# Memory layer: output products in float32r parts, spread over the next token tile

## What was changed

- `dense_out` works with parts in float32r: ScalarE copies each chunk of `g` (four of its 32 rows of slots) into a high part `gh`, GpSimd subtracts it from `g` into the low part `gl`. `key_out` is cut into a high and a low part in DRAM by GpSimd during the experts. For each of 32 rows there are two products: the high part of `g` times high and low `key_out` side by side (512 columns), and the low part of `g` times high `key_out` (256 columns).
- The high part of `key_out` stays in SBUF; the low part (4 MB) is read from DRAM anew for every tile, in eight chunks of 512 KB into a ring of two.
- `dense_out` of a tile runs in the next tile's step, two chunks after each quarter of its `dense_in`; `finish` adds two halves and comes at the end of the next step. The last tile's eight chunks follow the loop.
- VectorE's `select` is split around the third `weigh`; the second y table is multiplied in place.
- The loads of token tiles go from GpSimd's queue to SyncE's.

```diff
+class Turn:
+    def __init__(self, h, s):
+        self.h, self.s, self.n = h, s, 2 * h + s
+    def by(self, d):
+        s = (self.s + d) % 2
+        return Turn(self.h + (d + self.s - s) // 2, s)
...
-                for e in range(2, E):
+                piece_in, piece_out = t["piece_in"], t["piece_out"]
+                n0, late = len(t["pieces"]), len(t["late_pieces"])
+                mine = Own(pool, t["pool_own"], start=t["pool_own_to_here"])
+                def piece_from(j):
+                    pool.dma_start(raw[:, j % 2, :], t["late_pieces"][j]).then_inc(piece_in, 16)
+                def cut_piece(j):
+                    pool.wait_ge(piece_in, 16 * (n0 + j + 1))
+                    pool.wait_ge(piece_out, 32 * (n0 + j))
+                    gate(pool, t["gate"])
+                    mine.then(nc.gpsimd.tensor_copy(high[:, j % 2, :], raw[:, j % 2, :]))
+                    mine.then(nc.gpsimd.tensor_tensor(raw[:, j % 2, :], raw[:, j % 2, :], high[:, j % 2, :], ALU.subtract))
+                    pool.dma_start(t["cut_dram"][0, n0 + j], high[:, j % 2, :].bitcast(F32)).then_inc(piece_out, 16)
+                    pool.dma_start(t["cut_dram"][1, n0 + j], raw[:, j % 2, :]).then_inc(piece_out, 16)
+                    if j + 1 < late:
+                        piece_from(j + 1)
+                piece_from(0)
+                for j in range(late):
+                    if j % 5 or not 0 < j // 5 < 3:
+                        cut_piece(j)
+                        continue
+                    e = 1 + j // 5
                     pool.wait_ge(spent, e - 1)
                     if e > 2:
                         pool.wait_ge(w_late, 64 * (e - 2))
                     load(pool, e, w_late)
+                    cut_piece(j)
+                pool.wait_ge(piece_out, 32 * (n0 + late))
...
     with Stage(nc, "mt") as st:
-        key_in, key_out = st.sb("key_in", [P, KC, YH, P]), st.sb("key_out", [P, YH, D])
+        LRING = 2
+        key_in, key_out = st.sb("key_in", [P, KC, YH, P]), st.sb("key_out", [P, YH + LRING * YB, D], F32R)
+        gh, gl = st.sb("gh", [P, LRING, YB, P], F32R), st.sb("gl", [P, LRING, YB, P], F32R)
         iota_m, iota_t = st.sb("iota_m", [P, P], F16), st.sb("iota_t", [P, TOP, 2 * MH], F16)
         iota_y = st.sb("iota_y", [P, 2 * YH], F16)
...
         picks, picksT = st.sb("picks", [P, 2, QN, SEL], F16), st.sb("picksT", [P, QN, HT, RUN], F16)
-        hot_m, hot_y, hot_w = (st.sb("hot_m", [P, 2, HT, P], F16), st.sb("hot_y", [P, HT, 2 * YH], F16),
-                               st.sb("hot_w", [P, 2, WP, HT, 2 * YH], F16))
+        hot_m, hot_w = st.sb("hot_m", [P, 2, HT, P], F16), st.sb("hot_w", [P, 2, WP, HT, 2 * YH], F16)
         g = st.sb("g", [P, 2, YH, P])
         ps_c, ps_d = st.ps("psc", [P, CRING, 2, 512]), st.ps("psd", [P, 2, 512])
...
             first()
-            with eng.Fori(0, NT // 2 - 1) as i:
-                for off in range(2):
-                    step(i, off, 2)
-            for off in range(2):
-                step(NT // 2 - 1, off, 1 - off)
+            step(Turn(0, 0), 3, False)
+            with eng.Fori(0, NT // 2 - 2) as i:
+                for off in (1, 2):
+                    step(Turn(i + off // 2, off % 2), 3, True)
+            for n in range(NT - 3, NT):
+                step(Turn(n // 2, n % 2), NT - 1 - n, True)
+            last(Turn(NT // 2 - 1, 1))
+        def chunk_of(a, c):
+            return (a.by(-1), c) if c < ND else (a, c - ND)
...
+                def low_load(c):
+                    y = YH + c % LRING * YB
+                    sp.dma_start(key_out[:, y:y + YB, :].bitcast(F32).rearrange("p y d -> p (y d)").rearrange("p (c n) -> p c n", n=512),
+                                 t["cut_dram"][1, n0 + c * YB // 2:n0 + (c + 1) * YB // 2].rearrange("c p n -> p c n"))\
+                        .then_inc(low_in[c % LRING], 16)
...
+                def step(a, ahead, behind):
+                    for c in range(ND):
+                        if behind:
+                            sp.wait_ge(u_part, (a.n - 1) * ND + c + 1)
+                            low_load((c + LRING) % ND)
+                        if ahead == 3 and c == ND - 3:
+                            xl_load(a.by(3))
+                    if behind:
+                        out(a.by(-1))
+                        if ahead:
+                            sp.wait_ge(o_stored[1 - a.s], 16 * (a.by(-1).h + 1) + 1)
+                            xr_load(a.by(1))
...
+                def low_part(a, c):
+                    pool.wait_ge(high_out, a.n * ND + c + 1)
+                    nc.gpsimd.tensor_tensor(gl[:, c % LRING, :, :], g[:, a.s, c * YB:(c + 1) * YB, :], gh[:, c % LRING, :, :],
+                                            ALU.subtract).then_inc(low_out, 1)
...
+                def step(a, ahead, behind):
+                    if ahead >= 2:
+                        token_rows(a.by(2))
+                    for c in range(2, ND + 2):
+                        if behind or c >= ND:
+                            low_part(*chunk_of(a, c))
...
-                def dense_out(i, off):
-                    n = 2 * i + off
-                    pe.wait_ge(w_out, 2 * (n + 1) * NB + 2 * CRING)
-                    pe.wait_ge(final, n + 1)
-                    for y in range(YH):
-                        ins = nc.tensor.matmul(ps_u[:, 0:D], g[:, off % 2, y, :], key_out[:, y, :],
-                                               start=y == 0, stop=y == YH - 1)
-                    ins.then_inc(u_mm, 1)
+                def dense_out(n, c):
+                    if c == 0:
+                        pe.wait_ge(final, n + 1)
+                    pe.wait_ge(low_in[c % LRING], 16 * (n * (ND // LRING) + c // LRING + 1))
+                    pe.wait_ge(low_out, n * ND + c + 1)
+                    for y in range(c * YB, (c + 1) * YB):
+                        at = YH + c % LRING * YB + y % YB
+                        nc.tensor.matmul(ps_u[:, 0:2 * D], gh[:, c % LRING, y % YB, :], key_out[:, y:at + 1:at - y, :],
+                                         start=y == 0, stop=False)
+                        ins = nc.tensor.matmul(ps_u[:, 0:D], gl[:, c % LRING, y % YB, :], key_out[:, y, :],
+                                               start=False, stop=y == YH - 1)
+                    ins.then_inc(u_part, 1)
...
-                def step(i, off, ahead):
+                        dense_in(Turn(0, 0), j)
+                def step(a, ahead, behind):
                     for tb in range(NB):
-                        if ahead == 2 and tb < 2:
-                            half_scores(i, off + 2, tb)
-                        scatter(i, off, tb)
+                        if ahead >= 2 and tb == 1:
+                            half_scores(a.by(2), 0)
+                        scatter(a, tb)
+                        if ahead >= 2 and tb == 1:
+                            half_scores(a.by(2), 1)
                         if ahead:
                             if tb == 0:
-                                turn_picks(i, off + 1, ahead - 1)
-                            for j in range(tb * ND // NB, (tb + 1) * ND // NB):
-                                dense_in(i, off + 1, j)
-                    dense_out(i, off)
-                steps(pe, first, step)
+                                turn_picks(a.by(1))
+                            for j in (2 * tb, 2 * tb + 1):
+                                dense_in(a.by(1), j)
+                        if behind:
+                            for c in (2 * tb, 2 * tb + 1):
+                                dense_out(a.by(-1).n, c)
...
+                def high_part(a, c, reused=True):
+                    n, s = a.n, a.s
+                    if c == 0:
+                        act.wait_ge(w_out, 2 * (n + 1) * NB + 2 * CRING)
+                    if reused:
+                        act.wait_ge(u_part, n * ND + c - LRING + 1)
+                    nc.scalar.activation(gh[:, c % LRING, :, :], g[:, s, c * YB:(c + 1) * YB, :], ACT.Copy).then_inc(high_out, 1)
...
-                def step(i, off, ahead):
-                    for j in range(ND):
-                        if ahead == 2 and j % 2 == 0 and j < 4:
-                            scores_out(i, off + 2, j // 2)
+                        gelu(Turn(0, 0), j, False)
+                    exps(1)
+                def step(a, ahead, behind):
+                    for tb in range(NB):
+                        if ahead and tb == 0:
+                            picks_out(a.by(1).n)
+                        if ahead >= 2 and tb == 1:
+                            for c in range(2):
+                                scores_out(a.by(2).n, c)
                         if ahead:
-                            if j == 0:
-                                picks_out(i, off + 1)
-                            gelu(i, off + 1, j)
-                    if ahead == 2:
-                        exps(i, off + 2)
-                steps(act, first, step)
```

(197 more changed lines are left out.)

117 lines of the change are left out of this document (48 added, 69 removed).

## What the kernel has to compute

```python
def _L1_ffn_ref(inputs, gamma, beta, w_q, keys, key_in, key_out):
    ...
    sim = jnp.einsum('pbnhd,hkpd->pbnhk', q, keys)
    s, i = jax.lax.top_k(sim, k)
    ...
    scores, pk = jax.lax.top_k(all_scores, k)
    idx = jnp.take_along_axis(all_idx, pk, axis=-1)
    w_down = key_in[idx]
    w_up = key_out[idx]
    o = jnp.einsum('bnd,bnhkd->bnhk', inputs, w_down)
    o = jax.nn.gelu(o, approximate=False) * jax.nn.softmax(scores, axis=-1)
    return jnp.einsum('bnhk,bnhkd->bnd', o, w_up)
```

## Where the time went without the edit

| | |
|---|---|
| time, median of 3 runs | 3409.44 us (3408.6 to 3409.83) |
| the profiled execution: its own time, its span | 3405.54 us, 3403.9 us |
| memory stage, 2400 to 2700 us: busy TensorE, VectorE, ScalarE, GpSimd | 300.0, 264.2, 80.7, 16.4 us |
| 2500 to 2788 us: VectorE waits for `scatter`, `dense_out`, picks | 15.1, 7.8, 4.5 us |
| GpSimd, subtraction of 128x512 float32 (L826, experts' weights) | 1266 ns each |
| wide attention, 2000.02 to 2012.38 us | GpSimd sums eight 128x512 tiles; `aw_xn` on VectorE at 2008.66 us falls into it |
| VectorE per tile: one-hots 2 x 2288 + 2292 + 4 x 1217 ns, `finish` | 11.7 us, 0.48 us |
| DMA in the memory stage | 10 to 11 GB/s, share 0.03 |

### Profiler output for the unedited kernel

The page is one execution under the profiler, slowest core; times in us unless marked ns, Lnnn a source line. Parts: engine busy times, 40 slices in busy tenths (PEclk is TensorE's granted clock), DMA queues, the critical chain, the costliest instruction groups (busy, mean ns, idle before and its releaser), DMA issues. The chain is left out here.

```text
span 3403.9 us, 63024 instructions
## 1 busy us (share of the span) xinstructions
PE 3250.0 (95%) x22044; PEld 1939.7 (57%) x22044; DVE 2549.3 (75%) x5651; ACT 1654.6 (49%) x3034; POOL 583.2 (17%) x706
## 2 busy tenths in 40 slices
PE   9988999999999999769979999969999999999999
PEld 5652222222222222359954454458888988988888
DVE  5557889888898989263336655488888888888885
ACT  5534888888888888515534434222222222222221
POOL 0023232222323221130015333100000000000000
PEclk9987999999999999879989999989999999999999
DMA  7687767677776763144212222130000000000000
GB/s 282 238 246 92 122 124 127 118 132 119 131 124 126 125 97 64 61 176 154 87 54 71 80 80 82 38 122 13 9 11 12 9 11 12 11 11 11 11 12 7
DMA packets 157066, 290.29 MB, mean 85 GB/s; under 512 B 25512, under 2 KB 97040, under 8 KB 156368
## 3 DMA queue, kind: packets, MB, share of 16 engines
q1 hardware_dynamic: 131728, 218.29, 30.3%
q0 software_dynamic: 20144, 64.77, 5.6%
q10 hardware_dynamic: 5008, 5.00, 0.5%
HBM read 187.16 MB, written 100.41 MB: 84 GB/s over the span
## 5 line engine op out<-in xcount | busy, mean ns | idle before, releaser
L731 DVE TENSOR_REDUCE at_pmax<-at_psm 128x2 f32<-128x1024 f32 (+1 forms) x832 | 945.0, 1179 | 134.1 <-PE at_psm L559 129.4
L668 ACT ACTIVATE ring<-at_pss 128x512 f32<-128x512 f32 (+1 forms) x1664 | 895.3, 595 | 206.3 <-PE at_pss L583 203.1
L583 PE MATMUL at_pss<-at_qs,at_ks 99*128 99x512 bf16 (+1 forms) x1664 | 513.7, 387 | 17.0 <-issue 9.8
L1970 PE MATMUL mt_psd<-mt_xl,mt_key_in 128*128 128x128 f32 x4096 | 491.2, 279 | 4.5 <-DMA mt_key_out<-m_out 4.5
L1970 PEld LDWEIGHTS mt_psd<-mt_xl,mt_key_in 128*128 128x128 f32 x4096 | 469.8, 193 | 5.9 <-DMA mt_key_out<-m_out 4.6
L1996 PE MATMUL mt_psu<-mt_key_out,mt_g 128*128 128x256 f32 x2048 | 447.4, 379 | 1.3 <-DVE mt_g L2208 1.3
L591 PE MATMUL at_pso<-ring,at_vw 128*32 128x512 f32 (+1 forms) x3328 | 445.8, 608 | 0.0
L1996 PEld LDWEIGHTS mt_psu<-mt_key_out,mt_g 128*128 128x128 f32 x2048 | 386.7, 190 | 52.6 <-DVE mt_g L2208 1.4
L583 PEld LDWEIGHTS at_pss<-at_qs,at_ks 99*128 99x128 bf16 (+1 forms) x1664 | 116.4, 98 | 494.7 <-ACT ring L668 430.2
L2058 ACT ACTIVATE mt_g<-mt_psd 128x512 f32<-128x512 f32 x256 | 152.9, 598 | 353.5 <-PE mt_psd L1970 353.1
L557 PE MATMUL at_psm<-at_ks,at_qs 64*128 64x512 bf16 (+1 forms) x1024 | 272.2, 344 | 11.3 <-DVE at_pmax L731 9.6
(11 more groups left out here) (254 smaller groups left out, 4293.3 us busy)
## 6 DMA issues: line engine op xcount, KB each, us to landing
at_ks<-k_dram SPq DMA_DIRECT2D x192, 200.1 KB, 6.6
k_dram<-pj_kp SPq DMA_DIRECT2D x24, 800.5 KB, 5.5
xs_dram<-at_qf POOLq DMA_DIRECT2D x68, 256.0 KB, 3.0
v_dram<-pj_v SPq DMA_DIRECT2D x8, 1664.0 KB, 6.6
at_vd<-v_dram SPq DMA_DIRECT2D x32, 416.0 KB, 10.4
wide_ctxT<-ctxT SPq DMA_DIRECT2D x8, 1601.0 KB, 7.0
at_kh<-k_dram SPq DMA_DIRECT2D x124, 100.1 KB, 5.4
at_qs<-q_dram SPq DMA_DIRECT2D x192, 64.0 KB, 6.8
```

Of the source, the lines that this page charges most:

```text
L583: nc.tensor.matmul(ps_s[0:r, score_slot(u, n), :], ks[:, g, j, kt * P:kt * P + r], qs[:, g, j, :], start=True, stop=True).then_inc(s_mm, 1)
L668: nc.scalar.activation(pr[0:r, (NST * g + n) % PRING, :], ps_s[0:r, score_slot(u, n), :], ACT.Exp, scale=SCALE).then_inc(expd, 1)
L731: nc.vector.tensor_reduce(heads, found, AX.X, ALU.max).then_inc(m_red, 1)
L1970: ins = nc.tensor.matmul(ps_d[:, j % 2, y * P:y * P + P], key_in[:, k, j * YB + y, :], xl[:, s, k, :], start=k == 0, stop=k == KC - 1)
```

## Measured

The edit cost 4.8% of the run time.

The changed kernel takes 3571.26 us (median of 4 runs, 3570.25 to 3571.94) against 3409.02 us: 1.0477 times as long, 95% interval 1.0459 to 1.0495. The forecast was 3373 us. The profiled execution took 3571.58 us, its span is 3569.4 us.

A forecast was written before the change was run, and what follows sets the result against it. TensorE sets the memory stage's time: its step falls from 35.97 to 33.3 us, VectorE nearly level at 32.8; about 2 us delay makes 34.8. 37 us saved in 32 steps, about 5 given back: 3373 us, within 3325 to 3425.

The forecast's parts named there:

- The products: `dense_out` in the memory stage: 348 ns per row instead of 432, 11.1 us in all, TensorE's step 33.3 us.
- The contention: Memory stage: eight new GpSimd subtractions of some 1.27 us per step slow VectorE beside them; a step of 34.8 us.
- The delay on VectorE: VectorE's one-hots, some 12 us of a step, read SBUF twice and are slowed beside GpSimd: about 2 us.
- strongest way to the other side: Every GpSimd subtraction holds up VectorE for most of its length: step about 37 us, kernel near 3440 us; slower 0.16.
- The ends: Last tile gives back about 5 us waiting for loads; cutting `key_out` costs a few us, less than the shorter fill returns.
- The loads: Low part of `key_out`, 4 MB per step at about 120 GB/s: DMA has room, moving 10 GB/s before the change.

## Review

### Why the prediction was wrong

**The main cause.** GpSimd scales each tile's token rows for the score products. In the changed kernel these two small instructions stand in its queue behind two of the new subtractions, and so they begin while VectorE builds its one-hots. VectorE holds them off: both together take 7.07 us in place of 0.9 to 1.3 us, and end 0.24 us after the last one-hot. TensorE, which sets the step, waits 4.4 us for them and then gets a granted clock of 0.50, so that the next 4.45 us of work (its length with the scaling moved ahead) take 7.36 us. The step went from 35.97 to 40.92 us, 149 us in 30 steps of the 162 us lost. Without these 4.4 + 2.9 us it would be 33.6 us, close to the 33.3 us forecast for TensorE alone. With GpSimd's scaling moved one step earlier, ahead of those two subtractions, and nothing else changed, the time came down from 3571.3 to 3448.6 us; with the scaling on ScalarE, at a later point of the step, it was 3441.0 us (one run). With the scaling left in its place and the eight subtractions replaced by a plain copy on ScalarE, which is not the true rest, the two scalings took 0.9 us and the kernel 3378.2 us (one run).

**The products: right.** The forecast was 348 ns for each of the 32 rows in place of 432 ns, and a TensorE step of 33.3 us. In the changed kernel's trace one row's 512-column product mostly starts 340 to 360 ns after that of the row before, with a 256-column product between; the first of eight rows takes about 430 ns. With GpSimd idle (the scaling and a copy in place of the subtractions on ScalarE) the step is 34.18 us, of which TensorE waits 0.73 us (13.2 us in 18 steps): 33.4 us of work.

**The contention: the step that failed.** The prediction saw that GpSimd's subtractions and VectorE's one-hots slow each other, but reckoned one direction only: "I expect about 2 us of such delay, a step of 34.8 us", all of it on VectorE. It left out what else stood in GpSimd's queue, and for whom. Before the change the scaling fell into VectorE's search, where the two took about 1.25 us and TensorE waited for none in the steps, so it looked free. The other direction cost 4.4 us of waiting and 2.9 us of slow clock in each step, more than the 2.7 us that the products gave. The trace of the kernel before had a sign of it. In the wide attention one of GpSimd's sums, whose median is 1.27 us, took 2.46 us while VectorE was at an instruction of its own on two tiles:

```profile
2004.29 2.46 POOL L1775 TENSOR_TENSOR aw_total<-aw_total,aw_sT 128x512 f32<-128x512 f32 x1
2004.34 1.27 DVE L1637 SCALAR_TENSOR_TENSOR x_rows<-aw_y,opened_sb,x_rows 128x1024 f32<-128x1024 f32 x1
```

**The delay on VectorE: right in kind, too small.** With the scaling moved ahead, the one-hots took 14.7 us of a step instead of 11.7 us, so the delay was 3.0 us, not 2. VectorE was then busy 288 of 300 us, 35.1 us of a step of 36.56 us, and the kernel was 1.2% slower than before. With the scaling on ScalarE and the subtractions replaced by a copy there as well, the one-hots fell back to 2.29 and 1.22 us and the time from 3441.0 to 3381.3 us. So without the failed step the change would still have lost: both runs in which GpSimd subtracts and TensorE does not wait for the scaling took 3441 to 3449 us. The 2 us rested on two means, 1100 and 515 ns, that each mix two cases: in the same trace the 20 `aw_xn` normalisations beside GpSimd's sums took 1.04 to 1.49 us, the eight others 0.41 us.

The prediction's strongest way to the other side, a step of about 37 us and 3440 us, has nearly these numbers, but not this way. It let every subtraction hold up VectorE for most of its length; 3.0 us is under a third of eight subtractions of 1.27 us. The rest of the 36.56 us lies elsewhere: to TensorE's 33.4 us of work come 2.0 us of waits for VectorE's picks and, as an estimate, 1.1 us of lower clock (granted 0.97 on average). That the numbers meet is in part luck.

**The ends: too hopeful.** About 5 us were forecast for the last tile, a few us for the cutting of `key_out`, and a fill (the first steps of the memory stage) that returns more than the cutting costs. The cutting is as small as forecast: the first `dense_in` starts 1.3 us later than before. But with GpSimd idle the shorter step should have given 54 us, and 25 us came. There the first `dense_in` starts 3.2 us later, TensorE waits 26.1 us in the fill against 12.4 us before, and some 15 us instead of 1.3 us at the end, 12.0 us of it for the low part's loads.

**The loads: right in the steps.** 512 KB land in 3.9 us (median), and TensorE waits for none of them between 2600 and 3200 us.

The Trainium skill, page "SBUF — State Buffer", section "SBUF: two separate sides", says that VectorE and GpSimd share a pair of ports under an exclusive lock, held for a whole instruction, when VectorE reads two operands from SBUF and GpSimd reads SBUF as well. The traces agree, both ways: a scaling lasted until 0.24 us after the last one-hot, and a one-hot that started beside a subtraction took 3.20 us instead of 2.29 us.

### What to carry to other kernels

When work is given to GpSimd, list everything in its queue and who waits for each piece: an instruction of 0.45 us that served TensorE in time can end up behind the new work and inside VectorE's long two-operand instructions, and then take up to 4.6 us. Cost the contention in both directions, and place what the limiting engine needs ahead of the bulk work. A wait of the limiting engine can cost more than itself: here 4.4 us of waiting brought 2.9 us of lower clock, in a stage in which TensorE had had no gaps before the change.

### What the runs showed of the hardware

- VectorE can keep GpSimd off through two back-to-back one-hots of 2.3 us: a 128x128 scaling of 0.45 us took up to 4.6 us, while ScalarE's same work beside the same one-hots took at most 0.49 us. It is not always so. With the scaling moved ahead, a subtraction that started beside a one-hot got its turn after that one, and the next one-hot was a good 1 us longer. No run shows what decides between the two cases. In the changed kernel:

```profile
2801.43 4.59 POOL L1992 TENSOR_SCALAR mt_xb<-mt_xl,mt_scale,mt_offset 128x128 f32<-128x128 f32 x1
2803.50 2.28 DVE L2310 TENSOR_TENSOR mt_hot_w<-mt_hot_w,mt_picksT 128x4096 f16<-128x4096 f16 x1
```

With the scaling moved ahead:

```profile
2717.88 3.31 POOL L1999 TENSOR_TENSOR mt_gl<-mt_g,mt_gh 128x512 fp32r<-128x512 f32 x1
2719.99 3.35 DVE L2311 TENSOR_TENSOR mt_hot_w<-mt_hot_w,mt_picksT 128x4096 f16<-128x4096 f16 x1
```

- After 4.4 us without products TensorE ran at a granted clock of 0.50 (1.2 GHz) for the 3.6 us that followed and at 0.70 on average for 3.8 us more, and at 1.00 after that, in a stage that had been granted 1.00 throughout. With GpSimd idle the waits of 0.8 us at most left the granted clock at 1.00.
- A float32r product whose 512 columns are two rows far apart in SBUF and one of 256 columns mostly take 340 to 360 ns together; 118 ns for each 256 columns, as the experts' products take, would make 354 ns, so the distance of the two rows costs nothing that can be seen.
